# Reading x in 128 pieces of 1 KB per chunk in place of 256 of 512 B, in a block of attention and a spiking MLP on 8 cores

## The chip, the cores and the metric

The kernel runs on the 8 cores of one Trainium2 chip. Each core takes one of the 8 batch entries; nothing passes between cores. The time is that of the device, in microseconds (us), of the slowest core. A core has five engines that run side by side: PE (TensorE, matmuls; its weight loads are PEld), DVE (VectorE), ACT (ScalarE), POOL (GpSimd) and SP (SyncE, here for issuing transfers). Two queues issue transfers, that of SP (q1 in the profile) and that of ACT (q10); both are served by the same 16 transfer engines of the core.

## The reference

For each of 8 batch entries, x has 1,024 rows of 128 floats:

```python
mod = (silu(c) @ wmod).reshape(8, 6, 1, 128)   # sa, ca, ga, sb, cb, gb
h = layernorm(x) * (1 + ca) + sa
q, k, v = h @ Wq.T + bq, h @ Wk.T + bk, h @ Wv.T + bv
x = x + ga * softmax(causal(q @ k.T) / sqrt(128)) @ v
h = layernorm(x) * (1 + cb) + sb
y = square(relu(h @ W_fc.T)) @ W_proj.T        # 512 hidden units
x = x + gb * (number of spikes in 5 steps driven by y) / 5
```

ga and gb are kept away from zero (at least 0.25 in size). The number of spikes is a count of five thresholds that y exceeds. Inputs and output are float32.

## The kernel before

**Layout.** The 1,024 rows of a core are 8 tiles of 128 rows. On chip, `x_in` has the row within the tile on the 128 partitions, and side by side on each partition the 8 tiles with 128 floats (512 B) each. Two tiles are a chunk: `rows(c)` names chunk c, of four. In memory the host leaves x as it is, row after row, so `x_v` (line 65) views it with the row within the tile first. A chunk, 128 KB, is thus 256 pieces of 512 B: for each partition two rows that lie 64 KB apart.

**Loads.** At the start the SP queue issues the four chunks of x, then mod_b (192 KB), the weights fc and proj (256 KB each) (lines 245 to 251). The ACT queue issues, at the same time, qk (the weights Wq and Wk and the columns c, bq and bv; 128 pieces of 1,036 B), mod_a and gate_v (128 pieces of 1,024 B each) (lines 669 to 671). Each load has a semaphore of its own, and who needs it waits for it.

**The start on the engines.** The order of every engine is written out by hand. PE runs 15 matmuls on a constant (`warm_up`), then `q_weight` (line 328, needs qk), 8 fillers (`keep_busy`), `modulation_a` (lines 335 and 336, needs mod_a and the silu column), one filler, `t1(0)` (the transposes of the normalised chunk 0, line 386), one filler, `gate_a_rows` (needs gate_v), `q_bias_column`, `bias_rows`, `t1(1)`, `modulation_b`, `query(0)` (lines 264 to 266, with the helper `three`), and so on: queries, values, scores, transposes of the probabilities, attention, and the two products of the MLP (`up`, `down`).

DVE runs the statistics of chunk 0 (`statistics1(0)`, lines 803 to 808; waits for the chunk), the silu column, the low part of the folded weight `m_l` (line 762), the statistics of chunk 1, `columns_a` (lines 751 and 752, the scale and shift from `modulation_a`), the statistics of chunk 2, `half_gate_a`, the statistics of chunk 3, and then on. ACT normalises chunks 0 and 1 (line 608), copies the key parts from PE's results (`copy_key`, `key_high_part`, lines 617 and 613), and POOL computes the standard deviations (lines 1043 to 1048 for chunks 0 and 1, line 1039 for 2 and 3) and the low part of the keys (line 1068). On POOL the order is: deviations of chunks 0, 1, 2, then the low part of the keys of chunk 0, on which `query(0)` waits, then the deviation of chunk 3.

**The end.** DVE compares each tile of the last product with five thresholds and adds (line 909), the gate is multiplied in, and SP or ACT stores the tile (64 KB, 128 pieces of 512 B).

Of the kernel before, what the change touches and what calls it, by code (L numbers as in the profile page):

```python
# [12 lines left out]
CORES = 8  # L13
# [32 lines left out]


def build(nc, x, w_qk, w_mod_a, w_gate_v, w_mod_b, w_fc_t, w_proj_t, out):
    T, D = x.shape
    P = 128  # L50
    assert D == P and T == 8 * P
    NT = T // P
    F = w_fc_t.shape[1]
    NF = F // P
    BANK = 512
    BLOCKS = BANK // P
    NC = NT // 2
    PAIR = 2 * P

# [2 lines left out]
    QK_SCALE = float(D) ** -0.5  # L62
    thetas = spike_thresholds()

    x_v = x.rearrange("(t p) d -> p t d", p=P)
    out_v = out.rearrange("(t p) d -> p t d", p=P)

    def tiles(c):
# [5 lines left out]
    def rows(c):  # L74
        return slice(2 * c, 2 * c + 2)
# [5 lines left out]
    def part_rows(o):  # L81
        first, n = PARTS[o]
        return slice(first, first + n)

    PT_SLOTS = [(t, h) for t in range(NT) for h in range(t // BLOCKS + 1)]

# [21 lines left out]
    with ctx:  # L108
        def sb(name, shape, dt=F32):
            return ctx.enter_context(nc.sbuf_tensor(name, shape, dt))  # L110
# [4 lines left out]
        def sems(name, n=NC):  # L115
            return [sem(f"{name}{i}") for i in range(n)]
# [5 lines left out]

        x_in = sb("x_in", [P, NT, D])
        qk_sb = sb("qk_sb", [P, 2 * D + 3])
# [22 lines left out]

        stats1, mv1 = sb("stats1", [P, NT, 6]), sb("mv1", [P, NT, 2])
        var1, rstd1 = sb("var1", [P, NT]), sb("rstd1", [P, NT])
        minus1, back1 = sb("minus1", [P, NT]), sb("back1", [P, NT])  # L150
        z1 = sb("z1", [P, NT, D])
# [27 lines left out]
        x_loaded = sems("x_loaded")  # L179
# [47 lines left out]
        @block.sync  # L227
        def _(sp):
            def load_x(c):
                sp.dma_start(x_in[:, rows(c), :], x_v[:, rows(c), :]).then_inc(x_loaded[c], 16)  # L230

            def load_mod_b():
                sp.dma_start(mod_b_sb[:, :], w_mod_b).then_inc(mod_b_loaded, 16)

            def load_fc():
                sp.dma_start(wfc_sb[:, :], w_fc_t).then_inc(fc_loaded, 16)

            def load_proj():
                sp.dma_start(wproj_sb[:, :, :], w_proj_t).then_inc(proj_loaded, 16)

            def store(o):
                sp.wait_ge(output_step[o], NUM_STEPS + 1)
                sp.dma_start(out_v[:, part_rows(o), :], y_out[:, part_rows(o), :]).then_inc(stored, 16)

            load_x(0)
            load_x(1)
            load_x(2)
            load_x(3)
            load_mod_b()
            load_fc()  # L250
            load_proj()
            store(1)
            store(2)
            store(0)
            store(5)
            store(4)
            sp.wait_ge(stored, 16 * NO)
# [919 lines left out]
```

## Time and profile before

| | |
|---|---|
| Time, median of 2 runs | 53.19 us (53.01 to 53.37) |
| Time of the profiled execution | 53.46 us |
| Span of its slowest core | 51.6 us (cores: 50.5 to 51.6) |
| Mean granted clock of PE | 0.983 to 1.000 by core |
| Busy, slowest core | PE 46.2 us (90%), DVE 39.5 (76%), ACT 30.7 (59%), POOL 25.4 (49%) |
| Read from memory, written | 1.64 MB, 0.52 MB |
| Packets of the transfers | 3,110, of which 288 under 512 B and 2,848 under 2 KB |
| Loads of x, issue to landing, median of 4 | 5.5 us |
| Load of qk, of mod_a, of gate_v, issue to landing | 3.0, 5.0, 6.4 us |

The profile is one execution, of its slowest core unless a core is named. The span runs from the first to the last instruction of a core. Busy time of an engine counts only its own work. A packet is one piece that a transfer engine moves; under 512 B are the small ones that signal the completion of a load, 16 for each. The share of 16 engines that a queue took in a stretch, times 16 times the stretch, divided by its packets, is the mean time that a packet occupied an engine.

### The profile page before, as it was taken

What the parts mean: (1) busy time and instruction counts of PE and PEld (TensorE: products, weight loads), DVE (VectorE), ACT (ScalarE), POOL (GpSimd) and SP (SyncE); (2) the same over time, 40 slices, a digit from 0 to 9 for tenths busy, and PEclk for the clock granted to TensorE, in tenths of its full rate; (3) what the DMA queues carried; (4) which work ended last, traced back from release to release, by engine and by line L of the source; (5) the groups of instructions that cost most, each with busy time, mean ns of one, the idle gap of its engine ahead of it and who ended that gap; (6) DMA issues with size and microseconds to landing.
All of it is one profiled execution on the core that took longest, in us unless ns stands there. A gap on an engine that the chain in (4) does not pass through costs nothing.

```text
span 51.6 us, 1141 instructions; the slowest of 8 cores (50.5 to 51.6 us)
## 1 busy us (share of the span) xinstructions
PE 46.2 (90%) x347; PEld 42.1 (82%) x347; DVE 39.5 (76%) x157; ACT 30.7 (59%) x73; POOL 25.4 (49%) x50
## 2 busy tenths in 40 slices
PE   4999999879999999999999999999999999997000
PEld 3765477779998998899999989999999999995000
DVE  0008555999999999699997994977999179899940
ACT  0284839666977999979348578493366934900000
POOL 5803561875799000180074979630435793974200
PEclk9999999999999999999999999999999999999995
DMA  0396995100000000000000000000000000006141
GB/s 0 70 277 162 246 272 189 55 2 0 0 0 6 0 13 6 0 0 0 0 0 0 0 13 0 0 0 0 0 0 0 0 6 13 0 0 196 33 126 52
DMA packets 3110, 2.24 MB, mean 43 GB/s; under 512 B 288, under 2 KB 2848, under 8 KB 3104
## 3 DMA queue, kind: packets, MB, share of 16 engines
q1 hardware_dynamic: 2240, 1.57, 11.2%
q10 hardware_dynamic: 864, 0.59, 4.6%
q8 instruction: 3, 0.05, 0.4%
q14 instruction: 3, 0.02, 0.2%
HBM read 1.64 MB, written 0.52 MB: 42 GB/s over the span
## 4 chain that ended last, share of the span: by engine, by line
PE 68%; DVE 11%; DMA 6%; POOL 5%; issue 3%; ACT 1%; POOLq 0%
PE psum L439 16%; PE psum L472 10%; PE psum L264 9%; PE psum L265 9%; PE psum L266 9%; PE psum L428 8%; DVE spikes L909 7%; DMA x_in<-x 6%; PE psum L403 4%; DVE stats L803 2%; PE psum L447 2%; POOL rstd L1045 1%; POOL key_l L1068 1%; POOL rstd L1039 1%; DVE y_out L916 1%
## 5 line engine op out<-in xcount | busy, mean ns | idle before, releaser
L909 DVE SCALAR_TENSOR_TENSOR spikes<-psum,spikes 128x128 f32<-128x128 f32 x40 | 8.9, 286 | 1.6 <-PE psum L472 1.3
L439 PE MATMUL psum<-values,probs_t 128*128 128x128 f32 x72 | 9.3, 276 | 0.0
L439 PEld LDWEIGHTS psum<-values,probs_t 128*128 128x128 f32 x72 | 8.6, 192 | 0.2 <-issue 0.2
L472 PE MATMUL psum<-wproj_sb,act 128*128 128x128 f32 x64 | 7.6, 275 | 0.0
L472 PEld LDWEIGHTS psum<-wproj_sb,act 128*128 128x128 f32 x64 | 7.4, 192 | 0.0
L661 ACT ACTIVATE relu<-psum 128x512 f32<-128x512 f32 x8 | 4.6, 596 | 3.4 <-PE psum L266 3.2
L632 ACT ACTIVATE probs<-logits,neg_max 128x128 f32<-128x128 f32 (+7 forms) x8 | 6.2, 772 | 0.7 <-DVE neg_max L847 0.7
L847 DVE CUSTOM_DVE_ANT_0 logits<-psum,mask 128x128 f32<-128x128 f32 (+7 forms) x8 | 5.7, 738 | 0.0
L803 DVE BATCH_NORM_STATS2 stats<-x_in 128x6 f32<-128x128 f32 x8 | 1.9, 283 | 4.5 <-DMA x_in<-x 4.5
L264 PE MATMUL psum<-h_h,wfc_h 128*128 128x256 f32 x16 | 4.8, 303 | 0.0
L428 PE MATMUL psum<-ident,probs 128*128 128x128 f32 x36 | 4.7, 273 | 0.0
L266 PE MATMUL psum<-h_h,wfc_l 128*128 128x256 f32 x16 | 4.5, 282 | 0.0
L265 PE MATMUL psum<-h_l,wfc_h 128*128 128x256 f32 x16 | 4.5, 281 | 0.0
L264 PE MATMUL psum<-key_h,q_h 128*128 128x384 f32 (+4 forms) x12 | 4.3, 359 | 0.0
L428 PEld LDWEIGHTS psum<-ident,probs 128*128 128x128 f32 x36 | 4.1, 141 | 0.2
L265 PE MATMUL psum<-key_l,q_h 128*128 128x384 f32 (+4 forms) x12 | 4.1, 344 | 0.0
L266 PE MATMUL psum<-key_h,q_l 128*128 128x384 f32 (+4 forms) x12 | 4.1, 342 | 0.0
L638 ACT ACTIVATE probs_t<-psum 128x384 f32<-128x384 f32 (+3 forms) x7 | 3.2, 451 | 1.5 <-PE psum L428 1.5
L318 PE MATMUL psum<-const-bfloat16-1.0 128*128 128x256 bf16 x15 | 3.4, 418 | 0.8 <-PEq L1170 0.8
L1091 POOL TENSOR_TENSOR spikes<-x,inverse_row 128x128 f32<-128x128 f32 x8 | 3.5, 458 | 1.0 <-DVE x L865 1.0
L1096 POOL TENSOR_TENSOR act<-relu 128x512 f32<-128x512 f32 x3 | 3.1, 1042 | 1.8 <-ACT relu L661 1.8
L1079 POOL TENSOR_TENSOR wfc_l<-wfc_sb,wfc_h 128x512 fp32r<-128x512 f32 x1 | 1.3, 1284 | 4.9 <-ACT wfc_h L603 4.9
(119 smaller groups left out, 113.6 us busy)
## 6 DMA issues: line engine op xcount, KB each, us to landing
x_in<-x SPq DMA_DIRECT2D x4, 128.0 KB, 5.5
out<-y_out SPq DMA_DIRECT2D x5, 64.0 KB, 1.6
wfc_sb<-w_fc_t SPq DMA_DIRECT2D x1, 256.0 KB, 6.9
wproj_sb<-w_proj_t SPq DMA_DIRECT2D x1, 256.0 KB, 7.1
mod_b_sb<-w_mod_b SPq DMA_DIRECT2D x1, 192.0 KB, 6.7
out<-y_out ACTq DMA_DIRECT2D x3, 64.0 KB, 1.6
qk_sb<-w_qk ACTq DMA_DIRECT2D x1, 129.5 KB, 3.0
mod_a_sb<-w_mod_a ACTq DMA_DIRECT2D x1, 128.0 KB, 5.0
```

The source lines that it names most:

```text
L264: mm(dst, a_h, b_h, start=True, stop=False)
L265: mm(dst, a_h, b_l, start=False, stop=False)
L266: return mm(dst, a_l, b_h, start=False, stop=True)
L318: mm(psum[:, FILL_BANK, 0:PAIR], warm[:, 0:P], warm[:, 0:PAIR], start=True, stop=True)
L428: last = nc.tensor.transpose(dst[:, i * P:(i + 1) * P], probs[t][:, k * P:(k + 1) * P], ident[:, :])
L439: last = mm(dst[:, 0:D], probs_t[t][:, k, :], values[:, k, :], start=k == 0, stop=k == t)
L472: last = mm(dst[:, i * P:(i + 1) * P], act2[c][:, j, own], wproj_sb[:, j, :], start=j == 0, stop=j == NF - 1)
L632: fn(probs[t][:, :], logits[t][:, :], ACT.Exp, bias=neg_max[:, t:t + 1], scale=-1.0, accum_out=row_sum[:, t:t + 1]).then_inc(soft_step[t], 1)
L661: fn(relu[c][:, 2 * u:2 * u + 2, :].rearrange("p j t -> p (j t)"), bank("FC", c, u), ACT.Relu)\
L847: v.tensor_tensor_reduce(out=masked, in0=score, in1=allowed, scale=-1.0, scalar=FAR, op0=ALU.add, op1=ALU.min, accum_out=neg_max[:, t:t + ...
L909: v.scalar_tensor_tensor(spikes[:, own, :], src, thetas[n], spikes[:, own, :], ALU.is_gt, ALU.add)\
L1091: g.tensor_tensor(spikes[:, t, :], x1[:, t, :], inverse_row[:, :], ALU.mult).then_inc(x1_step[t], 1)
```

## The change

The host lays x out anew before the kernel starts: for each core, partition p gets its 8 rows (p, 128 + p, ..., 896 + p) side by side, 4 KB in one stretch. The input `x` is declared with this shape, 128 x 8 x 128, the view `x_v` goes away, and the load of a chunk reads `x[:, rows(c), :]`: for each partition 1 KB in one stretch, which is also one stretch of `x_in`. A chunk is then 128 pieces of 1 KB, each 4 KB behind the one before. The bytes, the four loads, their order and their semaphores stay. So do the output and everything else.

```diff
 def build(nc, x, w_qk, w_mod_a, w_gate_v, w_mod_b, w_fc_t, w_proj_t, out):
-    T, D = x.shape
-    P = 128
-    assert D == P and T == 8 * P
-    NT = T // P
+    P, NT, D = x.shape
+    assert D == P == 128 and NT == 8
+    T = NT * P
...
-    x_v = x.rearrange("(t p) d -> p t d", p=P)
     out_v = out.rearrange("(t p) d -> p t d", p=P)
...
             def load_x(c):
-                sp.dma_start(x_in[:, rows(c), :], x_v[:, rows(c), :]).then_inc(x_loaded[c], 16)
+                sp.dma_start(x_in[:, rows(c), :], x[:, rows(c), :]).then_inc(x_loaded[c], 16)
...
+    x_rows = x.reshape(CORES, -1, 128, d).transpose(0, 2, 1, 3)
     in_maps = []
     for b in range(CORES):
...
-        in_maps.append({k: np.ascontiguousarray(a) for k, a in {"x": x[b], "w_qk": w_qk, **shared}.items()})
+        in_maps.append({k: np.ascontiguousarray(a) for k, a in {"x": x_rows[b], "w_qk": w_qk, **shared}.items()})
```

## Rows read from the trace of the kernel before

**Rows 1.** Page, part 4: chain that ended last, by engine

```profile
PE 68%; DVE 11%; DMA 6%; POOL 5%; issue 3%; ACT 1%; POOLq 0%
```

**Rows 2.** Waits of PE (matmul), core 1 from 10 us: total us, times, longest

```profile
PE psum L264 <- POOL key_l L1068: 0.3, 1, 0.3
```

**Rows 3.** Span and mean granted clock of each core; four of eight

```profile
core 1: 51.6 us, clock 0.990
...
core 5: 51.5 us, clock 1.000
core 6: 50.5 us, clock 1.000
core 7: 51.6 us, clock 0.994
```

**Rows 4.** Timeline, core 1: start, us, engine, line, operation, idle before

```profile
8.29 0.49 DVE L803 BATCH_NORM_STATS2 stats<-x_in 128x6 f32<-128x128 f32 x2 [0.52 <-DMA x_in<-x]
...
9.28 0.69 POOL L1039 TENSOR_TENSOR rstd<-var,minus_half 128x2 f32<-128x2 f32 x1 [1.26 <-DVE var L808]
...
9.93 0.73 POOL L1068 TENSOR_TENSOR key_l<-key,key_h 128x256 fp32r<-128x256 f32 x1
...
10.71 0.39 PE L264 MATMUL psum<-key_h,m_h 128*128 128x256 f32 x1 [0.28 <-POOL key_l L1068]
```

**Rows 5.** Timeline, core 5, the same columns

```profile
4.88 0.49 PE L328 MATMUL psum<-qk_sb 128*128 128x128 f32 x2 [0.76 <-DMA qk_sb<-w_qk]
...
5.08 0.49 DVE L803 BATCH_NORM_STATS2 stats<-x_in 128x6 f32<-128x128 f32 x2 [5.08 <-DMA x_in<-x]
...
10.78 0.37 PE L264 MATMUL psum<-key_h,m_h 128*128 128x256 f32 x1
```

**Rows 6.** Timeline, core 7

```profile
4.44 0.80 PE L328 MATMUL psum<-qk_sb 128*128 128x128 f32 x2 [0.32 <-DMA qk_sb<-w_qk]
...
4.63 0.49 DVE L803 BATCH_NORM_STATS2 stats<-x_in 128x6 f32<-128x128 f32 x2 [4.63 <-DMA x_in<-x]
...
10.85 0.36 PE L264 MATMUL psum<-key_h,m_h 128*128 128x256 f32 x1
```

**Rows 7.** Timeline, core 6

```profile
3.78 0.20 ACT L567 ACTIVATE silu_den<-qk_sb 128x1 f32<-128x1 f32 x1 [0.25 <-DMA qk_sb<-w_qk]
...
3.98 0.49 DVE L803 BATCH_NORM_STATS2 stats<-x_in 128x6 f32<-128x128 f32 x2 [3.98 <-DMA x_in<-x]
...
9.68 0.37 PE L264 MATMUL psum<-key_h,m_h 128*128 128x256 f32 x1
```

**Rows 8.** Timeline, core 3

```profile
10.03 0.39 PE L264 MATMUL psum<-key_h,m_h 128*128 128x256 f32 x1
```

**Rows 9.** Transfers, core 1, 2.6 to 3.2 us: packets, MB, share of engines

```profile
q1 hardware_dynamic: 177, 0.09, 48.7%
q10 hardware_dynamic: 104, 0.10, 48.6%
```

**Rows 10.** Transfers of core 1, 1.8 to 3.4 us

```profile
q1 hardware_dynamic: 399, 0.20, 44.7%
q10 hardware_dynamic: 152, 0.14, 35.6%
```

**Rows 11.** Transfers of core 1, 4.8 to 5.4 us

```profile
q1 hardware_dynamic: 196, 0.10, 73.6%
q10 hardware_dynamic: 76, 0.07, 35.8%
```

**Rows 12.** The page, part 3: the SP queue over the whole span

```profile
q1 hardware_dynamic: 2240, 1.57, 11.2%
```

**Rows 13.** Timeline, core 1: issues on the SP queue

```profile
0.73 1.98 SPq L230 DMA_DIRECT2D x_in<-x  x4
...
2.75 0.47 SPq L233 DMA_DIRECT2D mod_b_sb<-w_mod_b  x1
```

## The prediction

> **What bounds the kernel now.** The profiled execution took 53.46 us on the outside; the longest spans, those of cores 1 and 7, are 51.6 us [rows 3], so 1.86 us lie around the span. I read the chain by engine first: 68% of it is PE, and 6% is a transfer [rows 1], which can only be the start of the kernel. Next the waits of PE from 10 us to the end: there is one, 0.3 us, before the first of the three matmuls of `query(0)` (line 264) [rows 2]. From that matmul on PE runs one queue without a gap until the last `down`, and what follows is the tail of DVE and the stores. So the beginning of `query(0)` should fix the end. The cores confirm it: it begins at 10.71, 10.78, 9.68 and 10.85 us on cores 1, 5, 6, 7 [rows 4 to 7], and the spans less that are 40.9, 40.7, 40.8 and 40.8 us [rows 3]. The spans differ by 1.1 us among these cores, the remainder by 0.2. The kernel's time is thus the latest `query(0)` of eight cores, plus 40.8, plus 1.86.
>
> **What makes `query(0)` begin** differs by core, and this is what the timelines up to 11 us are to show. On core 5 it is chunk 0 of x: DVE's statistics wait for it until 5.08, and `query(0)` follows 5.70 us later; on core 6, where chunk 0 is there at 3.98, it follows 5.70 us later too [rows 5, 7]. On core 7 chunk 0 is early enough (4.63); there PE sat until 4.44 for the weights qk, its `q_weight` took 0.80 us against 0.49 on core 5, and `query(0)` comes 6.41 us after that start [rows 5, 6]. On core 1 it is chunk 2: DVE idles 0.52 us for it until 8.29, then come rstd(2) on POOL at 9.28, key_l(0) behind it on the same engine at 9.93, and PE at 10.71 after 0.28 us of waiting [rows 4]. The three late cores lie within 0.14 us of each other with three different last waits. A gain must come to all three.
>
> **The change, part by part.** The host's transpose is outside the measured time. No instruction, wait, semaphore or order is changed. SP issues the same four loads; they take 1.98 us together, 0.50 each, with 256 pieces, and the mod_b load, which has 128 pieces, takes 0.47 [rows 13]. The issue is therefore costed at nothing, bounded by 4 x 0.03 = 0.12 us of SP's queue, which has nothing waiting behind it but later loads. What changes is the cost of the pieces on the 16 transfer engines, and how the two queues share these.
>
> *Cost of the pieces.* An engine moves 8 KB of each chunk: 16 packets of 512 B now, 8 of 1 KB after. Neither queue shows a 1 KB piece of x, but the ACT queue (q10) carries pieces of 1 KB (mod_a, gate_v) and 1,036 B (qk) beside it. From 2.6 to 3.2 us q1 has 177 packets in 48.7% of 16 x 0.6 us, 26.4 ns each, q10 has 104 in 48.6%, 44.9 ns each [rows 9]: two old pieces cost 52.8 ns, a new one 44.9, so 7.9 x 8 = 0.06 us less per chunk and engine. From 1.8 to 3.4, with the start, it is 28.7 ns against 60.0 [rows 10]: 2.6 ns more per KB, 0.02 us lost per chunk. From 4.8 to 5.4 it is 36.0 against 45.2 [rows 11]: 0.22 us won per chunk. I take 0.06, as the middle row shows both queues at work with the least standing still, and keep -0.22 and +0.02 as ends. That adds up along the queue: chunk 0 lands 0.06 earlier, chunk 2 0.19 (three chunks), chunk 3 0.25.
>
> A rule speaks for less. The Trainium skill, "DMA: Bandwidth & Descriptors", section "Why small descriptors are slow (HBM only)", puts the overhead of a packet at some 3 cycles beside one cycle for each 32 B. By it two old pieces have 38 cycles, one new piece 35, 8% less; the row shows 15% less. By the page the gain would be an estimated 0.03 us for chunk 0 and 0.10 for chunk 2.
>
> *Sharing of the engines.* On cores 5, 6 and 7 chunk 0 is used 0.20, 0.20 and 0.19 us after qk [rows 5 to 7]; both are first in their queues. Eight packets of 26.4 ns are 0.21 us, which is what remains of x if an engine takes one piece of x for one of qk: qk's 8 are through after 8 of x's 16. If so, each qk piece will wait for 44.9 ns of x in place of 26.4, and qk lands up to 8 x 18.5 = 0.15 us later, while chunk 0, rid of its extra pieces, still lands 0.06 earlier. Were the sharing by bytes, qk would gain the 0.06 as well. The engines are still filling when both begin, and x has a few pieces ahead (152 packets of q10 stand beside 399 of q1 in the first 1.6 us, less than one to two [rows 10]), so I take a third of it, +0.05 for qk, and keep -0.06 and +0.15.
>
> *The sum by core.* Core 1: chunk 2 0.19 earlier puts stats(2) at 8.10; its other bound is DVE's own queue, free at 8.29 - 0.52 = 7.77. `query(0)` moves to 10.52; its cover is PE's queue, free at 10.71 - 0.28 = 10.43 [rows 4]. Core 5: chunk 0 earlier by 0.06, `query(0)` at 10.72. Core 7: qk later by 0.05, at 10.90; chunk 0's earlier landing buys nothing, since PE's fill is what ends last there. The latest core goes from 10.85 to 10.90, +0.05, in this execution. Which of the three kinds is latest varies with the landings: with each in turn the shift is +0.05, -0.06 and -0.19, and the mean of these, -0.07, is what I expect of a median. Against the profiled execution that is 53.46 - 0.07 = 53.39; that execution lies 0.27 above the median of the runs, so against the median it is 53.19 - 0.07 = **53.1 us**, 0.1% faster: no change. A difference below 2%, 1.06 us, is about what a measurement of this kernel cannot tell from none.
>
> **The rivals.**
>
> *The whole gain arrives (faster, but within 2%).* If the 0.22 of rows 11 is the price of a chunk, chunk 0 comes 0.22 earlier and chunk 2 0.65, and the first bytes of qk gain too. For it: that row is of a time in which x is most of the traffic. Against it: the floor. Core 1 can give 0.28 before PE's queue holds it [rows 4], and core 3, with the fill of PE as its last wait and no late transfer, begins `query(0)` at 10.03 [rows 8], which a core such as 7 can't undercut. 10.85 - 10.03 = 0.82 us is thus the most that x and qk can give: 52.4. I put this case at 52.4 to 52.9.
>
> *qk pays.* Strict one-for-one sharing: qk +0.15, core 7 at 11.00, 53.3; if the slower fill of PE falls on a core with late qk (core 5 has both qk at 4.88 and the quick fill [rows 5]), 4.88 + 6.41 + 0.15 = 11.44, 0.59 later than now: 53.8. For it: the 0.20 us between qk and x on three cores. Against: only the cores bound by qk pay.
>
> *The pieces lie apart in memory (slower by over 2%).* Now a chunk is 128 KB in one stretch; after, a chunk is 1 KB out of every 4 KB over all 512 KB of x. If memory serves such a pattern from a part of its channels, the first chunk suffers most, as all cores start together. A late first chunk has its price in the rows: 5.08 on core 5 against 3.98 on core 6, 1.10 us [rows 5, 7]. Were core 5 to be that much later again, `query(0)` begins at 11.88 and the time is 53.19 + 11.88 - 10.85 = 54.2; it is over 2% from a chunk 0 that is used later than 6.21 us. For it: the start is where engines stall, with 60.0 ns a packet on q10 against 44.9 later [rows 9, 10]. Against: no row shows a load with such a step. [...]
>
> *The pieces aren't what is said.* If 1 KB were still sent as two pieces of 512 B, nothing changes: 53.2. The queue's count would stay at 2,240 [rows 12].
>
> **How the numbers follow.** The forecast, a shift of -0.2 to +0.15 by shares and prices as above: 0.60. The whole gain: 0.20. qk pays: 0.13. Same pieces: 0.03, which lands with the forecast. Memory: 0.04. For the range I take the forecast with its ends, 52.9 to 53.4, reach down into the second case to 52.7 and up through most of the qk case to 53.6; outside lie half of the whole gain (0.10), the end of qk (0.03), memory (0.04), 0.17 in all. Faster by over 2% needs 52.13, below the floor of 52.4: 0.03 for a mistake in it. Slower by over 2% is the memory case, 0.04. Within: 0.93.
>
> **What would show it.** The SP queue has 512 packets fewer, 1,728 in place of 2,240, at the same bytes. In a stretch from 2.6 to 3.2 us packets of q1 take about 45 ns each. Chunk 0 is used at the same time as qk or up to 0.1 us after it, not 0.20: right for one-for-one sharing; still 0.20 would refute it. The span less the start of `query(0)` stays 40.7 to 40.9 on every core; if it doesn't, the argument that the start alone counts is wrong. Chunk 2 no longer keeps DVE waiting longer than some 0.3 us. Chunk 0 later than now on most cores would be the memory case. And were the latest `query(0)` before 10.03 us, the floor would be wrong.

## The result: 1.1% slower, 53.93 us against 53.30

The changed kernel takes 53.93 us in the median of 11 runs, the kernel before 53.30 us in 10 runs beside it. The ratio is 1.0107, with a 95% interval of 1.0071 to 1.0142. Two later sets of runs gave 1.0144 (1.0093 to 1.0195) and 1.0143 (1.0086 to 1.0201). By the bound of 2% the first set shows no change, and the intervals of the later ones reach up to it; against 1 all three are slower, and 53.93 lies above the range of 52.7 to 53.6. These ratios leave disturbed runs out, and the three profiled executions of the changed kernel are such: each has a core that ends later than in the runs compared (53.0 to 53.7 us against 51.7 to 52.5), so I read the cores one by one.

The page of the changed kernel, its header, parts 2 and 3, and the chain by engine:

```profile
span 53.0 us, 1141 instructions; the slowest of 8 cores (50.4 to 53.0 us)
...
DMA packets 2598, 2.24 MB, mean 42 GB/s; under 512 B 288, under 2 KB 2336, under 8 KB 2592
...
q1 hardware_dynamic: 1728, 1.57, 10.1%
...
PE 75%; DMA 8%; DVE 8%; ACT 3%; issue 1%
```

The SP queue has 1,728 packets in place of 2,240 [rows 12] and the same 1.57 MB: the pieces are what the change says. The spans by core:

```profile
core 0: 51.9 us, clock 0.992
core 1: 50.4 us, clock 0.980
core 2: 53.0 us, clock 1.000
core 3: 51.9 us, clock 1.000
core 4: 51.2 us, clock 0.991
core 5: 51.8 us, clock 0.990
core 6: 51.7 us, clock 1.000
core 7: 50.5 us, clock 1.000
```

The spans are of three kinds. Cores 1 and 7 end at 50.4 and 50.5 us, as early as the best core before [rows 3]; cores 0, 3, 5 and 6 end at 51.7 to 51.9, near the latest cores of the runs compared; and core 2 ends at 53.0, of which more below. The timeline of core 0 (start us, us, engine, line, operation, idle time before it and who ended it; the lines are two lower than before) shows the second kind:

```profile
3.76 0.48 DVE L801 BATCH_NORM_STATS2 stats<-x_in 128x6 f32<-128x128 f32 x2 [3.76 <-DMA x_in<-x]
...
7.46 0.49 DVE L801 BATCH_NORM_STATS2 stats<-x_in 128x6 f32<-128x128 f32 x2 [1.53 <-DMA x_in<-x]
...
7.78 0.35 PE L333 MATMUL psum<-silu,mod_a_sb 128*128 128x1 f32 x2 [0.28 <-issue]
...
8.39 0.16 DVE L749 TENSOR_SCALAR scale_a<-psum 128x1 f32<-128x1 f32 x1
...
8.65 0.31 ACT L581 ACTIVATE shift_wide<-shift_a 128x128 f32<-128x128 f32 x1 [2.01 <-DVE shift_a L750]
...
10.51 0.20 PEld L384 LDWEIGHTS psum<-ident,z 128*128 128x128 f32 x2 [0.56 <-ACT z L606]
...
11.15 0.36 PE L262 MATMUL psum<-key_h,m_h 128*128 128x256 f32 x1
```

DVE has chunk 0 at 3.76 and idles 1.53 us for chunk 1 until 7.46. Before, one core of the sixteen in two profiles used chunk 1 as it landed (core 2 of the second, at 6.13 after 6.11); on core 1 of the first the wait was for chunk 2, 0.52 us [rows 4]. `columns_a` stands behind these statistics in DVE's order, so the scale of the keys is ready at 8.39, ACT's `widen_shift` has then idled 2.0 us for the shift beside it, and key copies, `normalise1(1)`, `t1(1)` and `query(0)` follow at 11.15, 3.69 us after the statistics began. PE's `modulation_a` starts at 7.78; mod_a landed at 7.69. Both loads of the second pair are late. The statistics of chunk 1 before, on core 1 (chunk 1 landed at 5.69) and core 5 (6.03), with no wait in front:

```profile
6.05 0.48 DVE L803 BATCH_NORM_STATS2 stats<-x_in 128x6 f32<-128x128 f32 x2
...
7.17 0.48 DVE L803 BATCH_NORM_STATS2 stats<-x_in 128x6 f32<-128x128 f32 x2
```

The transfers of core 0 between 3.8 and 5.0 us (packets and bytes of all queues, with the busy digits of the 16 engines above them):

```profile
DMA  0000000000000000000000000000000000000000
...
DMA packets 0, 0.00 MB, mean 0 GB/s; under 512 B 0, under 2 KB 0, under 8 KB 0
```

Nothing begins to move in 1.2 us. The queues are not empty; chunk 1 and mod_a are both issued. Of the packets that began just ahead of the gap many are held up. From 3.4 to 4.2 us, where the whole time of a packet counts in the stretch in which it began, so that a share can pass 100%:

```profile
q1 hardware_dynamic: 27, 0.03, 157.9%
q10 hardware_dynamic: 2, 0.00, 0.4%
```

27 packets of q1 hold 157.9% of 16 engines in 0.8 us, 0.75 us each in the mean. In the trace 14 of them, all of 1 KB on q1 and begun between 3.37 and 3.65 us, take 1.4 to 1.8 us each; the median packet of 1 KB takes 46 ns in the same load, as I had priced it. In the three profiles each of the twelve cores with a late chunk 1 has 8 to 17 packets of over 1 us in its first 8 us, and each of the other twelve at most 2; core 0 here has the longest gap, 1.4 us, the other late cores 0.1 to 0.8. On core 1, which ends at 50.4, the same 1.2 us look like this:

```profile
DMA  4352972299790904697969999945869963963294
...
DMA packets 248, 0.22 MB, mean 187 GB/s; under 512 B 29, under 2 KB 248, under 8 KB 248
```

### The profile page after: what moved, and what is told of

It reads as the page before. It is cut to its first block, busy times and chain, and to the rows that moved or that the text cites. A ratio compares the mean times of both kernels' runs of the same rounds, so it can differ in the third digit from the quotient of the medians.

```text
span 53.0 us, 1141 instructions; the slowest of 8 cores (50.4 to 53.0 us)
## 1 busy us (share of the span) xinstructions
PE 46.7 (88%) x347; PEld 42.3 (80%) x347; DVE 39.8 (75%) x157; ACT 30.3 (57%) x73; POOL 25.4 (48%) x50
## 3 DMA queue, kind: packets, MB, share of 16 engines
q1 hardware_dynamic: 1728, 1.57, 10.1%
## 4 chain that ended last, share of the span: by engine, by line
PE 75%; DMA 8%; DVE 8%; ACT 3%; issue 1%
PE psum L437 15%; PE psum L470 10%; PE psum L262 9%; PE psum L264 9%; PE psum L263 9%; DMA qk_sb<-w_qk 8%; PE psum L426 7%; DVE spikes L907 6%; PE psum L320 6%; PE psum L401 3%; PE psum L384 2%; PE psum L445 2%; PE psum L326 2%; ACT z L606 1%; DVE y_out L914 1%; ACT key_h L611 1%
## 5 line engine op out<-in xcount | busy, mean ns | idle before, releaser
L320 PE MATMUL psum<-const-bfloat16-1.0 128*128 128x512 bf16 x10 | 4.3, 574 | 0.0
```

The costliest lines, as they stand in the source:

```text
L320: mm(psum[:, FILL_BANK, :], warm[:, 0:P], warm[:, :], start=True, stop=True)
```

## The experiments

The theories after the result. **Memory**: a chunk's pieces now lie 4 KB apart over all 512 KB of x, and reads of that pattern stall. **Sharing**: pieces of 1 KB take more of each engine beside qk and mod_a. All kernels below start from the changed kernel. The ratio is to the kernel before, run beside them; the landings are those of the last of a load's 16 completions, the mean over the eight cores of a profile, in us.

| kernel | ratio (95% interval) | qk | chunk 0 | mod_a | chunk 1 | chunk 2 |
|---|---|---|---|---|---|---|
| before, two profiles | 0.9996 (0.9962 to 1.0031) | 4.07, 3.94 | 4.27, 4.14 | 5.34, 5.44 | 5.30, 5.31 | 7.43, 7.40 |
| changed, three profiles | 1.0107, 1.0144, 1.0143 | 4.18, 4.45, 4.28 | 3.87, 4.05, 4.04 | 6.70, 6.61, 6.36 | 6.34, 6.12, 6.03 | 7.44, 7.10, 7.02 |
| one stretch a chunk, two profiles | 0.9973 (0.9937 to 1.0009), 0.9954 (0.9910 to 0.9998) | 3.79, 3.88 | 3.58, 3.69 | 4.90, 5.17 | 4.66, 4.89 | 6.43, 6.53 |
| step 2 KB | 0.9992 (0.9954 to 1.0030) | 3.80 | 3.60 | 5.18 | 4.81 | 6.95 |
| step 5 KB | 0.9986 (0.9953 to 1.0019) | 3.89 | 3.68 | 5.06 | 4.75 | 6.64 |
| step 8 KB | 1.077 (medians of all runs) | 4.16 | 3.97 | 7.50 | 6.86 | 9.65 |
| 512 B, spread | 1.0125 (1.0055 to 1.0194), two runs of six | 3.31 | 3.78 | 4.36 | 6.64 | 7.40 |
| chunk 1 alone in a stretch | 0.9962 (0.9925 to 0.9998) | 3.88 | 3.69 | 5.97 | 5.74 | 6.59 |
| chunk 1 alone 4 KB apart | 1.0015 (0.9976 to 1.0053) | 4.15 | 3.92 | 5.93 | 5.41 | 6.59 |
| `columns_a` first | 1.047 (medians of all runs) | 3.93 | 3.72 | 6.48 | 5.97 | 7.27 |

**One stretch for each chunk** (stretch_1k): pieces of 1 KB, side by side.

```diff
-                sp.dma_start(x_in[:, rows(c), :], x[:, rows(c), :]).then_inc(x_loaded[c], 16)
+                sp.dma_start(x_in[:, rows(c), :], x[c]).then_inc(x_loaded[c], 16)
-    x_rows = x.reshape(CORES, -1, 128, d).transpose(0, 2, 1, 3)
+    x_rows = x.reshape(CORES, 4, 2, 128, d).transpose(0, 1, 3, 2, 4)
```

> The host puts each chunk in one stretch of 128 KB, with 1 KB for each partition side by side: same pieces as the changed kernel, no step between them. Memory theory: the loss goes, ratio 0.99 to 1.00, chunk 1 is used at about 6 us on all cores. Sharing theory: the loss stays at 1.01, and qk still comes after chunk 0.

The loss is gone, 0.9973, with the same size and number of pieces. Sharing falls as the cause. Core 0 again, the same columns as above:

```profile
3.44 0.49 DVE L802 BATCH_NORM_STATS2 stats<-x_in 128x6 f32<-128x128 f32 x2 [3.44 <-DMA x_in<-x]
...
3.75 0.20 ACT L566 ACTIVATE silu_den<-qk_sb 128x1 f32<-128x1 f32 x1 [0.33 <-DMA qk_sb<-w_qk]
...
5.58 0.48 DVE L802 BATCH_NORM_STATS2 stats<-x_in 128x6 f32<-128x128 f32 x2
...
6.61 0.16 DVE L750 TENSOR_SCALAR scale_a<-psum 128x1 f32<-128x1 f32 x1
...
9.53 0.36 PE L263 MATMUL psum<-key_h,m_h 128*128 128x256 f32 x1
```

The statistics of chunk 1 begin at 5.58 with no wait, 1.88 us earlier than in the changed kernel, and `query(0)` 1.62 us earlier. Chunk 0 is used at 3.44, ahead of qk at 3.75, as in the changed kernel: the new order of the two isn't what costs.

**Pieces of 512 B, spread** (spread_512): chunk c takes tiles c and c + 4 of a partition's 4 KB, which the host fills so that they are the right rows.

```diff
-                sp.dma_start(x_in[:, rows(c), :], x[:, rows(c), :]).then_inc(x_loaded[c], 16)
+                sp.dma_start(x_in[:, rows(c), :], x[:, c::4, :]).then_inc(x_loaded[c], 16)
-    x_rows = x.reshape(CORES, -1, 128, d).transpose(0, 2, 1, 3)
+    x_rows = x.reshape(CORES, 4, 2, 128, d).transpose(0, 3, 2, 1, 4).reshape(CORES, 128, 8, d)
```

> Pieces of 512 B as before, but the two rows of a partition lie 2 KB apart and the partitions 4 KB apart, so a chunk is spread over all 512 KB as in the changed kernel. Memory theory: slower than before, 1.01, with chunk 1 late. Sharing theory: as before, 1.00, qk used 0.2 us ahead of chunk 0.

Chunk 1 is as late with small pieces (6.64), while mod_a (4.36) and qk (3.31) are early: neither the size of the pieces nor a late qk is needed for that. The ratio, 1.0125, rests on only two of the six runs. Core 3:

```profile
7.18 0.49 DVE L801 BATCH_NORM_STATS2 stats<-x_in 128x6 f32<-128x128 f32 x2 [1.21 <-DMA x_in<-x]
...
10.76 0.37 PE L262 MATMUL psum<-key_h,m_h 128*128 128x256 f32 x1
```

From the late statistics to `query(0)` it is 3.58 us, near the 3.69 above, so a late chunk 1 alone moves `query(0)`. That it alone makes the whole loss isn't shown: the latest `query(0)` of this profile, 10.76, is no later than in the two profiles before (10.85 and 10.57), and the 53.0 us of core 3 come from 42.2 us behind `query(0)` in place of 40.7, at a granted clock of 0.959.

**The step doubled, and the step off the power of two** (pitch_8k, pitch_5k): the host leaves 4 KB or 1 KB of zeros behind each partition's 4 KB.

```diff
+    # step 8 KB
+    x_rows = np.concatenate([x_rows, np.zeros_like(x_rows)], axis=2)
+    # step 5 KB
+    x_rows = np.concatenate([x_rows, np.zeros_like(x_rows[:, :, :2])], axis=2)
```

> The changed kernel with the host leaving 4 KB of zeros behind the 4 KB of each partition, so pieces of 1 KB lie 8 KB apart and x spreads over 1 MB. Memory theory: at least the loss of the changed kernel, 1.01 to 1.03, chunk 1 later still. Sharing theory: 1.01, as the changed kernel.

> The changed kernel with 1 KB of zeros behind the 4 KB of each partition, so the pieces of 1 KB of a chunk lie 5 KB apart and x spreads over 640 KB. Theory A, the pieces meet on few channels of the memory because their step is a power of two: with 5 KB they don't, the ratio to the kernel before falls to 0.99 to 1.00 and chunk 1 is used at 6.1 us at the latest. Theory B, what costs is the spread itself, over more memory: at least the loss of the changed kernel, 1.012 to 1.03, chunk 1 at over 7 us on some cores.

With 8 KB the median is 57.55 us against 53.46, and the fastest run 57.07 against 53.13: 7.4 to 7.7% slower, more than either theory had; now chunk 2 is the latest, 9.65. Core 5 of it:

```profile
10.55 0.49 DVE L802 BATCH_NORM_STATS2 stats<-x_in 128x6 f32<-128x128 f32 x2 [2.47 <-DMA x_in<-x]
...
12.97 0.38 PE L263 MATMUL psum<-key_h,m_h 128*128 128x256 f32 x1 [0.26 <-POOL key_l L1067]
```

Not all of this is the loads themselves. Cores 1, 4 and 7, with a granted clock of 0.995 to 1.000, end at 53.1 us, 1.5 us after the latest core before, or 2.9%. On cores 0, 3 and 5 (0.954 to 0.963) 42.1 to 42.5 us follow `query(0)` in place of 40.7: on core 0 PE runs no matmul from 8 to 10 us, and its granted clock is 0.55 from 12 to 14 us. The late loads leave PE idle, and the lower clock comes on top.

With 5 KB, over more memory than in the changed kernel (640 KB), the loss is gone: 0.9986, and chunk 1 lands at 4.75. It is not the spread that costs but the step: 4 and 8 KB cost, 5 KB doesn't. Theory B falls; of theory A the runs show the step, not the channels.

**Half the step** (pitch_2k): two chunks share a stretch of 256 KB.

```diff
-                sp.dma_start(x_in[:, rows(c), :], x[:, rows(c), :]).then_inc(x_loaded[c], 16)
+                sp.dma_start(x_in[:, rows(c), :], x[c // 2, :, c % 2]).then_inc(x_loaded[c], 16)
-    x_rows = x.reshape(CORES, -1, 128, d).transpose(0, 2, 1, 3)
+    x_rows = x.reshape(CORES, 2, 2, 2, 128, d).transpose(0, 1, 4, 2, 3, 5)
```

> Two chunks share a stretch of 256 KB, so the 1 KB pieces of a chunk lie 2 KB apart. Both theories put it between one stretch (0.997) and 4 KB apart (1.011 to 1.014): 1.000 to 1.005, chunk 1 in the mean at 5.0 to 5.5 us after the start. If it equals one stretch, the cost has a threshold between 2 and 4 KB.

0.9992, just under what was expected, with an interval that holds both 0.997 and 1.003. Chunk 1 at 4.81 is below the expected 5.0 and like one stretch (4.66, 4.89); chunk 2 at 6.95 is 0.4 to 0.5 us later. The step costs little at 2 KB.

**Chunk 1 alone in a stretch, and chunk 1 alone 4 KB apart** (one_stretch, one_spread). The other chunks are as in the changed kernel, or as in stretch_1k.

```diff
+                # one_stretch; x_one holds chunk 1 alone
+                sp.dma_start(x_in[:, rows(c), :], x_one if c == 1 else x[:, rows(c), :])
+                # one_spread; x_one holds all of x as in the changed kernel
+                sp.dma_start(x_in[:, rows(c), :], x_one[:, rows(c), :] if c == 1 else x[c])
```

> The changed kernel, but chunk 1 alone comes from a stretch of 128 KB of its own; chunks 0, 2 and 3 stay 4 KB apart. If the loss comes from chunk 1's own pieces, which hold up DVE's statistics and mod_a beside them: chunk 1 and mod_a land at about 5 us, ratio 0.99 to 1.00. If the stall is a state of the memory that any spread load before it brings about (chunk 0's), chunk 1 is still late and the ratio 1.01.

> The reverse of one_stretch: chunks 0, 2 and 3 each in one stretch, chunk 1 alone in pieces of 1 KB that lie 4 KB apart. If chunk 1's own step is all of the loss: chunk 1 and mod_a land at 6 to 7 us in the mean, ratio 1.01. If it takes several loads with that step at the same time (chunks 0 and 1 in flight together): chunk 1 at about 5.5 us, ratio 0.997 to 1.002.

Neither landing is clear of the other theory. With chunk 1 in a stretch, chunk 1 still comes at 5.74 and mod_a at 5.97, a good half of the way to the changed kernel, yet the ratio is 0.9962. With chunk 1 alone spread, chunk 1 comes at 5.41, mod_a at 5.93, ratio 1.0015. Each has part of the lateness and neither has the loss. That it takes neighbouring loads with the step fits this, but isn't shown. The time stays, as a chunk 1 of 5.7 is still used without a wait, or almost; core 4 with chunk 1 in a stretch, where it landed at 5.90:

```profile
3.72 0.48 DVE L801 BATCH_NORM_STATS2 stats<-x_in 128x6 f32<-128x128 f32 x2 [3.72 <-DMA x_in<-x]
...
5.92 0.49 DVE L801 BATCH_NORM_STATS2 stats<-x_in 128x6 f32<-128x128 f32 x2
...
9.54 0.36 PE L262 MATMUL psum<-key_h,m_h 128*128 128x256 f32 x1
```

**`columns_a` first** (columns_first): DVE's order in the changed kernel.

```diff
             m_low_part()
-            statistics1(1)
             columns_a()
+            statistics1(1)
```

> The changed kernel with DVE's columns_a ahead of the statistics of chunk 1, so that the late chunk 1 no longer stands in front of the scale of the keys. If the late chunk 1 alone makes the loss, through this queue: ratio 1.00. If mod_a, late by as much as chunk 1, holds PE's modulation_a to the same moment (7.78 us on core 0, beside the statistics at 7.46): no gain, 1.010 to 1.015.

Both expectations missed: the median is 55.97 us against 53.45, 4.7% slower, and the fastest run 54.91 against 53.05, 3.5%. Core 0:

```profile
8.02 0.35 PE L333 MATMUL psum<-silu,mod_a_sb 128*128 128x1 f32 x2 [1.30 <-DMA mod_a_sb<-w_mod_a]
...
8.64 0.16 DVE L749 TENSOR_SCALAR scale_a<-psum 128x1 f32<-128x1 f32 x1 [2.19 <-PE psum L334]
...
8.78 0.47 DVE L801 BATCH_NORM_STATS2 stats<-x_in 128x6 f32<-128x128 f32 x2
...
12.35 0.37 PE L262 MATMUL psum<-key_h,m_h 128*128 128x256 f32 x1
```

PE waited 1.30 us for mod_a, so mod_a is a late load in its own right. But now the statistics of chunk 1 stand behind `columns_a` on every core, late chunk or not (on core 1, chunk 1 landed at 4.92 and its statistics began at 7.40), and all that follows them moves. I had counted the wait that was taken away and not the queue that was put behind the new one. The run doesn't part the two waits; the timeline of the spread pieces of 512 B does.

**The two kernels and the stretch once more** (before_again, after_again, after_third, stretch_again).

> The kernel before, unedited, for a second profile. Ratio 1.00. Chunk 1 lands at 5.0 to 5.5 us in the mean of the cores, chunk 0 is used 0.2 us after qk on every core, and the span less the start of query(0) is 40.6 to 40.9 us.

Chunk 0 is used 0.17 to 0.22 us after qk on seven cores; on core 2, where chunk 0 is used at 3.54, the difference is 0.01, but its completions are 0.17 after those of qk. The rest is as expected: 0.9996, 5.31 for chunk 1, and 40.7 to 40.9 us from `query(0)` to the end.

> The changed kernel once more, unedited, for a second profile and interval on the chip of the other runs of this set. Both theories: 1.01 of the kernel before. Memory (pieces 4 KB apart stall the transfers): in the profile chunk 1 is used after 6.5 us on some cores, with stretches of nearly no traffic between 3.5 and 5.5 us. Sharing (pieces of 1 KB take engine time from qk): qk is used after chunk 0 on all cores, as in the first profile, and no such gap need appear.

> The changed kernel, unedited, for a third profile. Ratio 1.011 to 1.014. Chunk 1 lands at over 7 us on several cores and at over 6 us in the mean; chunk 0 is used 0.2 us ahead of qk.

1.0144 and 1.0143. In all three profiles chunk 1 is late on four cores: 0, 3, 5, 6, then 0, 2, 5, 7, then 1, 3, 5, 6 (6.47 to 7.44 us), and not on the other four (4.73 to 5.71).

> One stretch for each chunk with pieces of 1 KB, once more, to see whether it beats the kernel before: 0.997 with an interval that with the first set excludes 1.00, if the 0.06 us per chunk of the prediction and the earlier landings are worth their 0.1 to 0.2 us; 1.000 if not.

0.9954 (0.9910 to 0.9998), after 0.9973 (0.9937 to 1.0009). In the one set that has both, it beats the changed kernel by 1.7% (1.0144 against 0.9973). Whether it beats the kernel before isn't shown. One interval excludes 1, the other just doesn't, and the 0.9954 is without three runs of 53.35 to 53.51 us; the mean of all its eleven runs below 54 us is 53.18, against 53.32 for the 26 such runs of the kernel before: 0.9975.

## Why the prediction was wrong

- *The latest `query(0)` sets the end.* Right for the two kernels. In the three profiles of the changed kernel the span less the start of `query(0)` is 40.6 to 40.9 us on all 24 cores. In the other kernels it breaks in two ways. One is a late gate_v: on core 0 of the stretch kernel (50.8 - 9.53 = 41.3) it landed at 7.68, DVE's `half_gate_a` then idled 0.47 us for it by way of PE, and PE waited 0.18 us behind `query(0)` for the value weight that comes from it; on core 2 of the step of 2 KB (gate_v at 8.71) it is 41.1. The other is a lower granted clock (0.954 to 0.963) on cores 0, 3 and 5 with 8 KB, 42.1 to 42.5, and on two cores with the spread pieces, 42.0 and 42.2.
- *What bounds it, core by core.* Incomplete. I named three last waits: chunk 0, qk and chunk 2. Chunk 1 wasn't among them, as no core of that execution waited for it, and I asked only what moves the three. In that execution DVE began `statistics1(1)` 0.36 to 1.61 us after chunk 1 had landed on the same core. That is the cover, and the change used it up on half of the cores. This is the step that failed: I wrote that what changes is the cost of the pieces on the transfer engines and how the queues share them, so the place of the pieces in memory stood in the sum at nothing, and chunk 1 and mod_a didn't stand in it. The runs showed chunk 1 0.7 to 1.0 us later and mod_a 0.9 to 1.4 us later, and the loss gone when the step between the pieces was (0.9973, and 0.9986 at 5 KB). A load that is hidden is still a load that the change touches, and its cover has a size.
- *The price of a piece.* Right in the size of the median packet: 46 ns in the trace, 44.9 from [rows 9], and 27 for one of 512 B before. The mean of q1 from 2.6 to 3.2 us, which I had put at about 45, is 42 to 97 ns on the eight cores of the first profile. The sum per chunk was small beside what came. Chunk 0 landed 0.1 to 0.4 us earlier in the changed kernel, and 0.45 to 0.7 in the stretch kernel, where I had 0.06: the term was too small, and I took the middle row because least stood still in it, while [rows 11] gave 0.22. Chunk 2, which I had 0.19 earlier, landed at 7.0 to 7.4 against 7.4, and core 7 of the first profile waits 0.75 us for it, where I had said some 0.3 at most.
- *Sharing.* I expected chunk 0 0 to 0.1 us after qk. It is ahead of it on all cores of all three profiles, mostly by 0.2 us. Its first packet is 0.2 to 0.7 us ahead of that of qk in these profiles, and 0.2 to 0.8 before; 8 pieces against 8 at even turns would keep such a head start, and 16 against 8 lose it. I had seen that x is ahead and used it for qk, not for chunk 0.
- *Faster and qk-bound cases.* 10.03 us was no floor for a core: core 6 had its `query(0)` at 9.68 already before [rows 7], and cores reach 9.36 in these kernels, since the slow fill of PE isn't on every core. The latest `query(0)` of eight cores, for which I had used it, stayed above it in all fourteen profiles; the earliest is 10.12, with chunk 1 alone in a stretch. The rival in which qk is late and the fill slow occurs. Core 2 of the changed kernel:

```profile
5.00 0.20 ACT L565 ACTIVATE silu_den<-qk_sb 128x1 f32<-128x1 f32 x1 [1.58 <-DMA qk_sb<-w_qk]
...
5.02 0.80 PE L326 MATMUL psum<-qk_sb 128*128 128x128 f32 x2 [0.90 <-DMA qk_sb<-w_qk]
...
5.61 3.53 PE L320 MATMUL psum<-const-bfloat16-1.0 128*128 128x512 bf16 x8
...
12.27 0.36 PE L262 MATMUL psum<-key_h,m_h 128*128 128x256 f32 x1
```

  The eight fillers take 3.53 us, and `query(0)` comes 7.25 us after `q_weight`, more than the 6.41 that I had used. Such cores make executions of 55 us; it isn't the 1.1%, as the runs compared end at 51.7 to 52.5. qk was used after 4.8 us on 7 of 24 cores of the changed kernel, on 1 of 16 before and 0 of 16 with one stretch, but only the changed kernel's profiles are all of long executions, so these counts don't show that the change makes qk late more often.
- *The memory rival.* I gave it 0.04, put the damage on chunk 0 and called it over 2%, though my own price, 54.2, is 1.9%. The late landings that it named are what came; place and size were off, and whether channels of the memory are behind them wasn't measured. Chunk 0 isn't late at all, chunk 1 and mod_a are, by 0.7 to 1.0 and 0.9 to 1.4 us, of which the cover takes a part; the latest cores go from 51.3 to 51.6 us before to 51.9, and 0.57 us is 1.07%. The Trainium skill, "DMA: Bandwidth & Descriptors", section "Latency and other measured facts", has the rate falling from 207 GB/s at a row pitch of 512 KiB to 103 at 4 MiB, for tiles of 16 KiB a partition, and names a pitch padded by a few KiB as the remedy. Those pitches are far above 4 KB; here 4 KB cost 1.1 to 1.4% and 8 KB up to 7.7%, part of it by the clock, with 1 KB a partition. The remedy is borne out at this scale: 4 KB padded by 1 KB costs nothing. A figure from one size of transfer is no threshold for another.

## What to carry to other kernels

Making pieces larger on the memory side can cost more than it gives if it puts them 4 or 8 KB apart: lay each transfer out as one stretch, or pad the step. When a change touches a load that nobody waits for, write down how much cover the load has, and ask what would use it up. Before one wait is moved ahead of another in an engine's order, count what it puts behind it on the cores where nothing was late.

## What the runs showed of the hardware

- Reads of 1 KB pieces stalled at steps of 4 KB (chunk 1 at 6.0 to 6.3 us) and 8 KB (6.86, chunk 2 at 9.65), not of 2 (4.81) and 5 KB (4.75). That the pieces meet on few channels of the memory fits this; it wasn't measured.
- On core 0 of the changed kernel 14 packets of 1 KB took 1.4 to 1.8 us each, where the median one takes 46 ns, and then for over a microsecond no engine of the core began a packet of either queue.
- With pieces of 1 KB the stall of chunk 1 took one core of each two. Of cores 0 and 1, 2 and 3, 4 and 5, 6 and 7, exactly one had a late chunk 1 (over 6.4 us) and the other not (under 5.8) in all three profiles of the changed kernel and in that of `columns_a` first, 16 pairs of 16. With 8 KB it is again one of each two, at 7.8 to 8.4 us against 5.3 to 6.2; with the spread pieces of 512 B seven of the eight cores are late (6.4 to 7.2). The Trainium skill, "HBM Reference", section "Specifications (TRN2)", has two cores share one memory, which fits. Whether the stall needs both cores to read was not tried, as all cores run the same program.
- PE's eight fillers of 512 columns took 3.53 us on core 2 of the changed kernel, at a granted clock of 1.000 in that stretch, and 1.91 on core 5 before, with qk used at 5.00 and 4.86; on core 7 before they took 2.70. What makes the difference stays open.
